# Attention with heads of eight columns: row and column tiles of TensorE, unnormalised probabilities, a loop written out

## What was changed

`narrow_attention` no longer calls `heads_attention`; it has a block of its own, with these differences.

- Scores: the keys are placed so that the rows 0 to 63 hold heads 0 to 7 and the rows 64 to 127 heads 8 to 15 (`Kh`, 512 columns per batch instead of 1024). The two halves of the scores are two products over 64 rows each, into two banks. The mask products stay.
- Probabilities are not normalised before they are turned; POOL's multiplication and DVE's sums are gone. The exponentials are turned and stored as before, into two buffers in turn.
- Values are not multiplied by the output weights ahead. They are placed in blocks of 128 rows (2 heads x 64 keys) by 32 columns (4 heads x 8), and a tile's values are eight products whose outputs are 32 partitions x 128 queries, two for each quarter of the partitions. Eight more of the same shape with a constant of ones (`vmask`) give the sums of the exponentials in the same layout.
- DVE inverts the sums, 128 x 128 numbers now, and multiplies; one product with the output weights follows per tile.
- All queries are made in the prologue, the keys are all placed by ACT, and ACT does that before the square root of the norm.
- All 16 tiles are written out on every engine. A small load of the value bias and a few constants (`head8`, `vmask`, on POOL in the first block) are new.

```diff
-    heads_attention(k, hd, f"bo{n}", [(k.att_loaded, 64), (k.masks_made, 2)], before)
+            def normalise(t):
+                dve.wait_ge(pv_ready, t + 1)
+                own.settle(dve.reciprocal(rec[t % 2], PS[:, PV, P:2 * P]))
+                if t >= 2:
+                    dve.wait_ge(out_ready, t - 1)
+                dve.tensor_tensor(oT[t % 2], rec[t % 2], PS[:, PV, 0:P], ALU.mult).then_inc(scaled, 1)
...
+            for t in range(NT):
+                dve.wait_ge(score_ready, t + 1)
+                own.settle(dve.tensor_reduce(top[t % 2], heads(score[t % 2]), AX.X, ALU.max))
+                if t >= 4:
+                    dve.wait_ge(p_turned, t - 3)
+                dve.tensor_tensor(heads(SS[t % 4]), heads(score[t % 2]), over(top[t % 2], 2, C),
+                                  ALU.subtract).then_inc(shifted, 1)
+                if t >= 3:
+                    normalise(t - 3)
+                if t >= 4:
+                    add_out(t - 4)
+                if t >= 5:
+                    own.mark(count_tile(dve, k, k.X, t - 5, out_added, t - 4, None))
...
+            for h in range(H // 2):
+                act.activation(Kh[:, :, h, :], PS[:, KB, :].rearrange("p (b c) -> p b c", b=B), ACT.Identity,
+                               bias=masked_bk[:, h:h + 1], scale=k.head8[:, h:h + 1]).then_inc(k_placed, 1)
+            act.wait_ge(nm.var_ready, 1)
+            act.activation(k.mom[:, 6, :], k.mom[:, 4, :], ACT.Sqrt, bias=k.eps[:, 0:1],
+                           scale=1.0 / D).then_inc(nm.std_ready, 1)
...
+                for u in range(2):
+                    m = over(over(k.vmask[:, u, :], 1, 4), 1, B // 2)
+                    pool.tensor_tensor(V[:, half, :, u, :], Vb[:, half], m, ALU.mult).then_inc(v_placed, 1)
...
+                for h in range(2):
+                    rows = slice(64 * h, 64 * h + 64)
+                    pe.matmul(score[t % 2][:, bass.ts(h, BLK)], QT[rows, bass.ts(t, P)], Kf[rows, b, :], start=True,
+                              stop=False)
...
+            def values(t):
+                pe.wait_ge(p_stored, t + 1)
+                if t >= 1:
+                    pe.wait_ge(scaled, t)
+                b = t // 2
+                for u in range(2):
+                    for q in range(4):
+                        pe.matmul(PS[32 * q:32 * q + 32, PV, 0:P], V[:, b, q, u, :], PT[t % 2][:, bass.ts(2 * q + u, P)],
+                                  start=(u == 0), stop=(u == 1))
+                for u in range(2):
+                    for q in range(4):
+                        mm = pe.matmul(PS[32 * q:32 * q + 32, PV, P:2 * P], k.vmask[:, u, :],
+                                       PT[t % 2][:, bass.ts(2 * q + u, P)], start=(u == 0), stop=(u == 1))
+                mm.then_inc(pv_ready, 1)
...
+            for t in range(NT):
+                if t + 2 < NT:
+                    scores(t + 2)
+                turn(t)
+                if t >= 1:
+                    values(t - 1)
+                if t >= 2:
+                    output(t - 2)
```

More of the change, by code:

```diff
@@ L107, in _place @@
     return at
-NCOLS = _place(COLS, [("w_sim", 3), ("b1_0", E0 * K0), ("bq1", 1), ("bk1", 1), ("bv1", 1), ("gamma", 1), ("beta", 1),
-                      ("bq2", 1), ("bk2", 1), ("bv2", 1), ("bq3", 8), ("bk3", 8), ("bv3", 8)])
+NCOLS = _place(COLS, [("w_sim", 3), ("b1_0", E0 * K0), ("bq1", 1), ("bk1", 1), ("gamma", 1), ("beta", 1),
+                      ("bq2", 1), ("bk2", 1), ("bq3", 8), ("bk3", 8), ("bv3", 8)])
 NROWS = _place(ROWS, [("b_qv", D), ("bo1", D), ("bo2", D), ("bo3", D), ("ln_gamma", D), ("ln_beta", D),
@@ L142, in __init__ @@
         self.head2 = sb("head2", [P, 2])
+        self.head8 = sb("head8", [P, H // 2])
+        self.vmask = sb("vmask", [P, 2, 32])
         self.iota = sb("iota", [P, E2])
@@ L211, in count_tile @@
     dve.wait_ge(added, n)
-    if not isinstance(n, int):
+    if paced is not None and not isinstance(n, int):
         dve.sem_inc(paced, 1)
@@ L361, in fills @@
     dve.memset(k.head2[:], 0.0).then_inc(k.zeroed, 1)
+    dve.memset(k.vmask[:], 0.0).then_inc(k.zeroed, 1)
 def additive_masks(dve, k):
@@ L376, in constants @@
                                   pattern=[[-1, P]], channel_multiplier=1))
-    pool.wait_ge(k.zeroed, 3)
+    pool.wait_ge(k.zeroed, 4)
     own.settle(pool.affine_select(out=k.head16[:], in_=k.head16[:], compare_op=ALU.is_ge, fill=0.0, base=0,
@@ L382, in constants @@
                                   base=P // H - 1, pattern=[[P // H, H]], channel_multiplier=-1))
+    own.settle(pool.tensor_tensor(k.head8[:], k.head16[:, 0:H // 2], k.head16[:, H // 2:], ALU.add))
+    for s in range(2):
+        for u in range(2):
+            own.settle(pool.memset(k.vmask[64 * s:64 * s + 64, u, 8 * (2 * u + s):8 * (2 * u + s) + 8], 1.0))
     own.settle(pool.memset(k.head2[0:64, 0:1], 1.0))
@@ L1467, in narrow_attention @@
 def narrow_attention(k, n, wa, mask, per_tile, before=None, ahead=None):
[L1468 to L1475, removed]
@@ L1476, in narrow_attention @@
-    heads_attention(k, hd, f"bo{n}", [(k.att_loaded, 64), (k.masks_made, 2)], before)
+    nc, PS, RB = k.nc, k.PS, k.RB
+    nm = Norm(k, f"l{n}x", k.X, counted=(n == 1))
+    s = lambda what: k.sem(f"l{n}x_{what}")
+    vec, gps, bv_loaded = s("vector"), s("gpsimd"), s("bv_loaded")
+    v_ready, v_biased, v_placed, k_ready, k_placed = s("v_ready"), s("v_biased"), s("v_placed"), s("k_ready"), s("k_placed")
+    bk_masked, q_ready, q_stored, biased = s("bk_masked"), s("q_ready"), s("q_stored"), s("biased")
@@ new lines, in narrow_attention @@
+    score_ready, shifted, exped, p_turned, p_stored = s("score_ready"), s("shifted"), s("exped"), s("p_turned"), s("p_stored")
+    pv_ready, scaled, out_ready, out_added = s("pv_ready"), s("scaled"), s("out_ready"), s("out_added")
+    wq, wk, wv, wo = (wa[:, m, :] for m in range(4))
+    Kh = RB[:, 0:4096].rearrange("p (b h c) -> p b h c", b=B, h=H // 2)
+    Kf = RB[:, 0:4096].rearrange("p (b m) -> p b m", b=B)
+    V = RB[:, 4096:6144].rearrange("p (b t u e) -> p b t u e", b=B, t=4, u=2)
+    QT = RB[:, 6144:8192]
@@ new lines, in narrow_attention @@
+    SS = [RB[:, 8192 + HC * r:8192 + HC * (r + 1)] for r in range(4)]
+    PT = [RB[:, 12288 + HC * r:12288 + HC * (r + 1)] for r in range(2)]
+    rec = [RB[:, 14336 + P * r:14336 + P * (r + 1)] for r in range(2)]
+    oT = [RB[:, 14592 + P * r:14592 + P * (r + 1)] for r in range(2)]
+    Vb = RB[:, 14848:15872].rearrange("p (b t e) -> p b t e", b=B, t=4)
+    bv = k.RW[:, 0:D]
+    top = [k.RW[:, 128 + H * r:128 + H * (r + 1)] for r in range(2)]
+    masked_bk = k.RW[:, 160:160 + H // 2]
+    TURN, PV, OUT, KB = 4, 6, 7, 7
@@ L2030, in layouts @@
     a["wa2"] = c(np.stack([v["L2_xattn_q_w"], kv[:, :D], kv[:, D:], v["L2_xattn_proj_w"]], axis=1))
+    a["bv1"] = c(v["L1_xattn_bv"].reshape(1, D))
+    a["bv2"] = c(v["L2_xattn_kv_b"][D:].reshape(1, D))
     a["mask1"] = c(v["mask_SxS2_if1"].reshape(2, P, C).transpose(1, 0, 2))
@@ L2054, in layouts @@
     a["cols"] = c(np.concatenate([col(z) for z in (
-        v["L0_xattn_w_sim"], v["L0_ffn_b1"].reshape(-1), v["L1_xattn_bq"], v["L1_xattn_bk"], v["L1_xattn_bv"],
-        v["L1_ffn_bn_gamma"], v["L1_ffn_bn_beta"], v["L2_xattn_q_b"], kb[:D], kb[D:], v["L3_xattn_bq"],
+        v["L0_xattn_w_sim"], v["L0_ffn_b1"].reshape(-1), v["L1_xattn_bq"], v["L1_xattn_bk"],
+        v["L1_ffn_bn_gamma"], v["L1_ffn_bn_beta"], v["L2_xattn_q_b"], kb[:D], v["L3_xattn_bq"],
         v["L3_xattn_bk"], v["L3_xattn_bv"])], axis=1))
```

136 lines of the change are left out of this document (added).

## What the kernel has to compute

```python
q = (query @ Wq.T + bq).reshape(N, S, H, D).transpose(0, 2, 1, 3)
k = (key @ Wk.T + bk).reshape(N, T, H, D).transpose(0, 2, 1, 3)
v = (value @ Wv.T + bv).reshape(N, T, H, D).transpose(0, 2, 1, 3)
scores = jnp.einsum('nhsd,nhtd->nhst', q, k) / np.sqrt(D).astype(np.float32)
scores = jnp.where(attn_mask == 0, jnp.float32(-jnp.inf), scores)
attn = jax.nn.softmax(scores, axis=-1)
out = jnp.einsum('nhst,nhtd->nhsd', attn, v)
out = out.transpose(0, 2, 1, 3).reshape(N, S, E)
return out @ Wo.T + bo
```

## Baseline

| what | us |
| --- | --- |
| median of 3 runs (1674.0 to 1680.08) | 1678.55 |
| the profiled execution, its own time | 1676.64 |
| its span, from the first to the last instruction | 1674.7 |
| PE busy in the span | 1431.2 (85%) |
| DVE busy | 1097.6 (66%) |
| ACT busy | 948.3 (57%) |
| POOL busy | 978.6 (58%) |
| mean granted TensorE clock, 1 is full speed | 0.92 |

### Its profile

How to read it: one execution, slowest core, us unless ns; L and a number is a source line. 1 busy time by engine, 2 the same in 40 slices (tenths; PEclk the granted TensorE clock), 3 DMA queues, 4 the chain that set the end, 5 groups by cost and what they waited for, 6 DMA issues and landing times. The chain is left out here.

```text
span 1674.7 us, 24181 instructions
## 1 busy us (share of the span) xinstructions
PE 1431.2 (85%) x7276; PEld 1123.9 (67%) x7276; DVE 1097.6 (66%) x2144; ACT 948.3 (57%) x1456; POOL 978.6 (58%) x663
## 2 busy tenths in 40 slices
PE   4779999789688888778975999999899637999998
PEld 4657777466555666656664888787588536787876
DVE  5544544647479999975756666666446685666665
ACT  1258888543377887544533666555566425655554
POOL 1428888443199999924522777566244405766665
PEclk7679999799889999989977999999999958999999
DMA  6021110000000000030003444543200104444432
GB/s 229 0 40 44 45 44 31 0 1 0 0 1 1 1 0 0 1 151 1 0 1 94 127 128 123 167 128 101 104 1 1 50 1 126 120 134 123 127 124 88
DMA packets 51261, 103.00 MB, mean 62 GB/s; under 512 B 6216, under 2 KB 10640, under 8 KB 49648
## 3 DMA queue, kind: packets, MB, share of 16 engines
q1 hardware_dynamic: 51184, 102.04, 19.7%
HBM read 99.86 MB, written 2.16 MB: 61 GB/s over the span
## 5 line engine op out<-in xcount | busy, mean ns | idle before, releaser
L871 ACT ACTIVATE PS<-PS 128x512 f32<-128x512 f32 (+1 forms) x260 | 151.2, 582 | 217.5 <-PE PS L589 216.8
L1661 POOL TENSOR_TENSOR RA<-RW 128x1024 f32<-128x1024 f32 x128 | 246.7, 1966 | 29.9 <-ACT RW L1622 29.8
L964 POOL TENSOR_TENSOR l3f_hid_rest<-RW,l3f_hid_high 128x512 fp32r<-128x512 f32 x132 | 170.8, 1294 | 142.0 <-ACT l3f_hid_high L863 142.0
L964 POOL TENSOR_TENSOR l2f_hid_rest<-RW,l2f_hid_high 128x512 fp32r<-128x512 f32 x128 | 165.5, 1293 | 139.2 <-ACT l2f_hid_high L863 139.2
L964 POOL TENSOR_TENSOR l0f_hid_rest<-RW,l0f_hid_high 128x512 fp32r<-128x512 f32 x128 | 165.4, 1293 | 76.2 <-ACT l0f_hid_high L863 69.4
L924 DVE TENSOR_TENSOR RW<-RW,PS 128x512 f32<-128x512 f32 (+1 forms) x260 | 178.7, 687 | 11.1
L1692 PE MATMUL PS<-identf,RA 128*128 128x128 f32 x1024 | 140.9, 290 | 36.6 <-DVE RA L1583 32.9
L1692 PEld LDWEIGHTS PS<-identf,RA 128*128 128x128 f32 x1024 | 120.2, 148 | 71.2 <-DVE RA L1583 67.3
L1583 DVE SCALAR_TENSOR_TENSOR RA<-RA,RW,PS 128x1024 f32<-128x1024 f32 x128 | 157.0, 1277 | 11.7 <-ACT PS L1628 11.4
L1628 ACT ACTIVATE PS<-RA 128x1024 f32<-128x1024 f32 x128 | 130.1, 1026 | 54.4 <-DVE RA L1583 51.6
L924 DVE TENSOR_TENSOR RW<-RD,PS 128x512 f32<-128x512 f32 x128 | 87.9, 687 | 107.1 <-ACT PS L871 98.7
(11 more groups left out here) (323 smaller groups left out, 3673.7 us busy)
## 6 DMA issues: line engine op xcount, KB each, us to landing
RD<-l2f_kept SPq DMA_DIRECT2D x128, 256.0 KB, 3.6
RB<-l3f_kept SPq DMA_DIRECT2D x128, 256.0 KB, 3.7
RD<-l0f_kept SPq DMA_DIRECT2D x32, 256.0 KB, 3.1
RA<-in_w SPq DMA_DIRECT2D x2, 2048.0 KB
RA<-in_wg SPq DMA_DIRECT2D x2, 1024.0 KB, 8.0
RA<-in_wu SPq DMA_DIRECT2D x2, 1024.0 KB, 10.2
RA<-in_wd SPq DMA_DIRECT2D x2, 1024.0 KB, 11.9
RC<-in_wg SPq DMA_DIRECT2D x1, 2048.0 KB, 7.6
```

Source lines behind the costliest of these rows:

```text
L871: act.activation(gate, gate, e.func, bias=st.bias).then_inc(e.acted, 1)
L964: pool.tensor_tensor(rest, hid, high, ALU.subtract).then_inc(e.hidden_ready, 1)
L1661: pool.tensor_tensor(*pair_scores(r, h), ALU.add).then_inc(added, 1)
```

## Measured

Run time went down by 5.8%.

The changed kernel takes 1579.86 us (median of 4 runs, 1578.76 to 1583.33) against 1678.23 for the kernel before on the same chip: a ratio of 0.942, 95% interval 0.940 to 0.944.

What follows compares the result with a forecast made beforehand. PE was taken to bound the loops, falling from 5.5 to 5.1 us a tile. Loops -10.6 and -10.9, prologues -19.4 and -20.7 sum to -61.6: 1676.6 to 1615 us, range 1600 to 1632, with neighbours 1586 to 1682.

Steps and rivals of the forecast that it cites:

- What bounds the kernel: Narrow attention loops before the change: they go at PE's pace, 5.5 us a tile, with a small wait added.
- The prologues: Block start to first turn: 24.8 us instead of 44.2 in layer 1, 23.7 instead of 44.4 in layer 2.
- values and sums 17 x 0.112 = 1.90: PE's loop, per tile: 32 instructions on alternating column parts take n/2 + 1 slots, 1.90 us; bounds 0.90 and 3.58.
- scores 3 x 0.43 = 1.29: PE's loop, per tile: four score instructions on alternating row parts take three slots, 1.29 us; bounds 0.86 and 1.72.
- the loop's ends: Unhidden first store and, after the last values, normalisation, output product, addition and count: 3.7 us in layer 1.
- Changes of form: PE's loop: switching between 64 and 128 rows costs 0.4 us a tile, switching to 32 columns nothing.
- the rival that it becomes the pace: Loops: all array tiles work together, PE needs 3.7 us a tile, DVE sets the pace; 1593 us, chance 0.26.
- together 3.7: PE's loop: lower bound of 3.7 us a tile if all parts of the array work at once, against 5.1 forecast.
- my slots: PE's loop: starts follow list order, so n instructions on alternating parts take n/2 + 1 instruction times.
- Draining: Values and sums on PE: every step to another column tile drains, 0.2 us per product; 1782 us, chance 0.05.
- no overlap: PE's loops: array tiles don't work at once, loops 22.0 and 21.7 us longer; 1680 us, chance 0.16.
- the prologue's gain given back: Prologues: half clock throughout and unhidden waits for POOL and ACT; 1645 us, chance 0.06.

Runs made afterwards that it cites:

- the run with the root early: Changed kernel with ACT taking the norm's square root before all keys in layer 1, after four of eight in layer 2: 1575.97 us.
- parts in turn: Changed kernel with the list giving all four instructions of one column part before the next part's, for values and likewise for sums: 1583.86 us.
- whole parts: Changed kernel with the list giving all eight instructions of a column part, values and sums, before the next part's: 1622.02 us.

## Looking back

### Why the prediction was wrong

- *What bounds the kernel*: right as far as the rows show. PE filled the loops before but for 0.8 us in two tiles; the rest of the program moved by less than 1 us (1405.3 to 1406.1 outside the four stretches).
- *The prologues*: right, with the times of their steps: 24.8 and 23.7 us forecast, 24.70 and 23.30 measured. That the keys push the norm back, and by how much, is confirmed in layer 1 by the run with the root early. The agreement to 0.4 us is luck in part, as prologues that were left alone differ by up to 1.5 us.
- *The step that failed* is "values and sums 17 x 0.112 = 1.90", and with it "scores 3 x 0.43 = 1.29". They rest on the sentence that the first instruction of the next product can start only with the second one of the product ahead of it, as starts come in the order of the list. Measured are 0.46 + 0.55 and 0.86, nearly the lower bounds (0.90 and 0.86). The runs with parts in turn and with whole parts show the sentence to be wrong: a part's instructions wait for their own part only, and PE starts those of other parts past three that wait. In layer 1 the two terms are worth 15.7 us (16 tiles) and 5.6 us (13 tiles) of the loop; the forms below take 3.6 of it back and the loop's ends 1.5 (5.2 measured, 3.7 forecast), which leaves the 16.1 us by which the loop came out shorter than forecast. A smaller point was the reason for the choice between the ends: "nearer to the row of 1.79" was the row of a single part, so it spoke for one end, and no row spoke for a value between.
- *Changes of form*: 0.4 us forecast, some 0.6 measured: 0.2 each into and out of the 64-row form (output 0.42 instead of 0.22, scores 1.06 instead of 0.86), as the earlier trace rows has it for the way out, and about 0.1 into and out of the 32-column form (turns 0.97 instead of 0.87, sums 0.55 where the values take 0.46), where the earlier trace rows had shown nothing for 64 columns. The Trainium skill's page "TensorEngine Tiling (Array Packing)" (Key Properties) says that every change of mode drains the array; here the trace agrees, for 32 columns with half the price.
- *DVE*: the rival that it becomes the pace was the right mechanism, and should have been the forecast once the parts overlap. Its time of 1593 was too long: it took 4.1 us a tile and 5 for waits and the tail, where 3.97 a tile without a wait were measured, and its first subtraction came 1.7 us later in the block than the measured one (330.85). The estimate of the reciprocal, 0.93 us from the earlier trace rows, met 0.95. In truth DVE shares the pace with PE, whose 3.90 the forecast had as "together 3.7".
- *The Trainium skill*, page "TensorE: Matmul & The Clock Gate" (Part 3: Packing small matmuls): its 3.07 times for four row tiles was nearer than my slots (values and sums 1.17 us by it, an estimate; 1.90 by mine; 1.01 measured); the ratios measured are 3.85 for four column parts and 2.0 for two row parts. Its sentence that matmuls start strictly in the order of the program, on which my slots leaned too, is not what the run with whole parts shows.
- *Draining* and *no overlap* are excluded by the rows, *the prologue's gain given back* by the table.
- *Slips in the working* that change no conclusion: output, scores and turns add to 3.2 us at the forecast's prices, not 4.7; DVE's terms add to 4.03, not 4.1, still nearer to the 3.97 measured; the two terms named for the range give 1611 to 1636, not 1600 to 1632; the 1645 of the prologue rival has no sum behind it, and the bounds of the prologues, 4 us each, give 1623. "The parts of the array don't overlap", said for the DVE rival, can only mean that they lie in different places; in time they do overlap.

What stays open: why PE doesn't look past four waiting instructions of a part, and whether that number holds for row parts, was not tried.

### What to carry to other kernels

Where small products go to different parts of the array, price them at the busiest part alone, and order the list so that no part has more than four instructions in a row (four cost nothing here, eight cost 1.38 us a tile). When one engine's cost may fall by a factor, work out what the next engine needs to the same precision: here two engines ended within 0.07 us, and after that lightening one of them brought little as long as the other kept its pace. Of two ends far apart, a middle value needs a row of its own.

### What the runs showed of the hardware that was not expected

- PE starts matmuls out of the order of its list when they go to different parts: past three waiting ones of a part (0.46 us for sixteen), not past four (2.39 us instead of 1.01 for thirty-two).
- 32-bit products scale nearly in full with the parts: 3.85 times for four column parts (1.77 to 0.46 us), 2.0 for two row parts (1.71 to 0.86).
- A change into or out of the 32-column form costs about 0.1 us, one of the 64-row form 0.2, and going from the one straight to the other no more than from the 32-column form to the full array (0.09): the order of steps with different forms was worth 0.2 us a tile.
